# AdaLN, causal attention and expert layers: the causal mask moved from a TensorE product into VectorE's row maximum, and one normalisation moved to GpSimd

**Profile.** How to read it: one execution, slowest core, us unless ns; L and a number is a source line. 1 busy time by engine, 2 the same in 40 slices (tenths; PEclk the granted TensorE clock), 3 DMA queues, 4 the chain that set the end, 5 groups by cost and what they waited for, 6 DMA issues and landing times.

```text
span 1118.5 us, 21024 instructions
## 1 busy us (share of the span) xinstructions
PE 1064.6 (95%) x5812; PEld 858.1 (77%) x5812; DVE 817.3 (73%) x1800; ACT 648.3 (58%) x1328; POOL 539.8 (48%) x606
## 2 busy tenths in 40 slices
PE   5999999999999999999999999988999999999998
PEld 4787877777877778778777787776777777787886
DVE  5678777677787767777768777768777777777664
ACT  2566665466666556666646666655556555556554
POOL 4444443544444444444354544425655555555654
PEclk9899999999999999999999999999999999999999
DMA  8000000000000000000000000000000000000000
GB/s 275 2 0 0 0 0 1 1 0 0 0 0 0 0 0 0 0 0 0 0 0 1 0 0 0 19 1 1 1 10 1 10 9 0 9 10 1 10 10 10
DMA packets 12741, 10.74 MB, mean 10 GB/s; under 512 B 2048, under 2 KB 11808, under 8 KB 12320
## 3 DMA queue, kind: packets, MB, share of 16 engines
q1 hardware_dynamic: 12704, 10.30, 3.0%
HBM read 8.20 MB, written 2.10 MB: 9 GB/s over the span
## 4 chain that ended last, share of the span: by engine, by line
PE 75%; DVE 12%; issue 6%; ACT 3%; POOL 2%; DMA 1%; SPq 0%; DVEq 0%; ACTq 0%; POOLq 0%
PE mixed L329 20%; PE turned L1166 11%; PE scores L329 8%; PE turned L329 7%; PE scores L1155 6%; PE scores L1152 6%; PE scores L1156 5%; PE project L329 5%; DVE nmax L564 3%; DVE probs L850 2%; PE scores L1313 2%; PE scores L1154 1%; POOL pT_hl L493 1%; DVE probs L854 1%; ACT probs L939 1%
## 5 line engine op out<-in xcount | busy, mean ns | idle before, releaser
L329 PE MATMUL mixed<-pT_hl,v_hl 128*128 128x512 f32 (+3 forms) x1152 | 289.2, 368 | 0.6 <-DVE pT_hl L582 0.6
L947 ACT ACTIVATE pT_hl<-turned 128x512 fp32r<-128x512 f32 (+3 forms) x384 | 187.2, 489 | 173.0 <-PE turned L1166 173.0
L422 POOL TENSOR_SCALAR probs<-probs,rtotal 128x512 f32<-128x512 f32 (+6 forms) x224 | 164.6, 739 | 187.4 <-DVE rtotal L569 187.4
L493 POOL TENSOR_TENSOR pT_hl<-probs,pT_hl 128x512 fp32r<-128x512 f32 x136 | 175.8, 1293 | 147.4 <-ACT pT_hl L1043 147.1
L582 DVE TENSOR_TENSOR pT_hl<-turned,pT_hl 128x512 fp32r<-128x512 f32 (+3 forms) x384 | 209.3, 552 | 47.8 <-ACT pT_hl L947 42.2
L564 DVE TENSOR_REDUCE nmax<-scores 128x1 f32<-128x512 f32 (+7 forms) x256 | 192.5, 753 | 70.3 <-PE scores L1156 70.1
L939 ACT ACTIVATE probs<-scores,nmax 128x512 f32<-128x512 f32 (+7 forms) x256 | 189.3, 740 | 81.7 <-DVE nmax L564 81.7
L1166 PE MATMUL turned<-eye,probs 128*128 128x128 f32 x1152 | 190.5, 279 | 8.6 <-DVE pT_hl L582 3.0
L329 PEld LDWEIGHTS mixed<-pT_hl,v_hl 128*128 128x128 f32 x1152 | 179.1, 190 | 21.6 <-DVE pT_hl L582 8.8
L1166 PEld LDWEIGHTS turned<-eye,probs 128*128 128x128 f32 x1152 | 136.5, 141 | 54.4 <-issue 18.5
L850 DVE SCALAR_TENSOR_TENSOR probs<-scores,b,probs 128x512 f32<-128x512 f32 x128 | 95.8, 749 | 81.4 <-PE scores L329 70.3
(11 more groups left out here) (138 smaller groups left out, 1435.3 us busy)
## 6 DMA issues: line engine op xcount, KB each, us to landing
x<-in_L_attn_x_dram SPq DMA_DIRECT2D x4, 512.0 KB, 7.5
out_dram<-x SPq DMA_DIRECT2D x8, 256.0 KB, 2.3
w<-in_L_ffn_Wg_dram SPq DMA_DIRECT2D x1, 1024.0 KB, 7.0
w<-in_L_ffn_Wu_dram SPq DMA_DIRECT2D x1, 1024.0 KB, 7.3
w<-in_L_ffn_Wd_dram SPq DMA_DIRECT2D x1, 1024.0 KB, 9.0
wq<-in_L_attn_Wq_dram SPq DMA_DIRECT2D x1, 512.0 KB, 5.4
peT<-in_pe_dram SPq DMA_DIRECT2D x1, 512.0 KB, 5.4
qT<-in_L_attn_Wo_dram SPq DMA_DIRECT2D x1, 512.0 KB, 6.5
```

The lines of the kernel that those rows point to most:

```text
L329: mm = pe.matmul(to, left[a], right[c], start=first and n == 0, stop=last and n == 2)
L422: pool.tensor_scalar(probs[:, at], probs[:, at], rtotal[:, i:i + 1], 1.0, ALU.mult, ALU.mult)\
L493: pool.tensor_tensor(act_hl[:, LO, z, :], hf[:, r, :], f32(act_hl[:, HI, z, :]), ALU.subtract)\
L947: act.activation(pT_hl[:, HI, s % RING, at], turned[s % 2][:, at], ACT.Copy).then_inc(p_high, 1)
```

**Old kernel.**

| | before |
|---|---|
| median of 3 runs | 1120.12 us (1119.33 to 1120.92) |
| the profiled execution's own time | 1120.33 us |
| its span in the profile | 1118.5 us |
| TensorE (PE) busy over the span | 1064.6 us, 95% |
| VectorE (DVE) busy | 817.3 us, 73% |
| ScalarE (ACT) busy | 648.3 us, 58% |
| GpSimd (POOL) busy | 539.8 us, 48% |
| granted TensorE clock, mean | 0.993 |
| window 75 to 475 us, attention (142 rows, that is 17.75 heads, and two changes of sequence): PE, DVE, ACT, POOL busy | 391.11, 302.37, 243.82, 182.12 us |
| same window: idle of the PE queue that a score's wait on the exponential ended | 4.2 us, 16 times |
| same window: bf16 mask products | 142 of 230 ns each |

**Task.**

```python
q = (x @ Wq + bq).reshape(B, T, 8, 128)
kv = x @ Wkv + bkv
k, v = kv[..., :128], kv[..., 128:]
q = q + pe ; k = k + pe                       # sinusoidal positions
scores = einsum('bhqd,bkd->bhqk', q, k) / sqrt(128)
scores = where(causal, scores, finfo.min)
probs = softmax(scores, axis=-1)
attn = einsum('bhqk,bkd->bhqd', probs, v)
out = concat_heads(attn) @ Wo
x = x + gate * out
```

**Patch.** The mask product, its two operands and VectorE's row-4 normalisation go. "max" becomes one tensor_tensor_reduce: it reads the scores from PSUM and a bf16 row of zeros that ends in the mask, writes the negated masked scores as f32 into SBUF (for rows 0 to 6 the place of that row's probabilities, for row 7 the buffer yT), and gives the minimum of those as the negated maximum. "exp" reads that SBUF copy with scale -1. A score now waits for the max, and no longer for the exponential, of the row two places earlier. GpSimd normalises all eight rows. The order lists of the four engines are written anew. The routing weights' buffer weight4 now shares the probabilities' memory.

```diff
 PE_A = [("project", 0), ("turn", 0), ("apply_prev", 10), ("apply_prev", 11), ("score", 6), ("turn", 1), ("score", 5),
-        ("apply", 0), ("turn", 2), ("apply", 1), ("score", 4), ("turn", 3), ("apply", 2)]
-PE_B = [("score", 3), ("apply", 3), ("score", 2), ("turn", 4), ("turn", 5), ("project", 1), ("score", 1), ("turn", 6),
-        ("apply", 4), ("score", 0), ("turn", 7), ("apply", 5), ("turn", 8), ("apply", 6), ("turn", 9), ("apply", 7),
-        ("score", 7), ("turn", 10), ("apply", 8), ("turn", 11), ("apply", 9)]
-
-
-DVE_A = [("query", 0), ("inverse", 7), ("low", 0), ("out_prev", 1), ("max", 6), ("low", 1), ("max", 5),
-         ("inverse", 6), ("low", 2), ("max", 4), ("low", 3), ("inverse", 5), ("max", 3), ("inverse", 4), ("norm", 4)]
-DVE_B = [("out", 0), ("max", 2), ("inverse", 3), ("low", 4), ("inverse", 2), ("max", 1), ("low", 5), ("query", 1),
-         ("max", 0), ("inverse", 1), ("low", 6), ("inverse", 0), ("low", 7), ("low", 8), ("low", 9), ("max", 7),
-         ("low", 10), ("low", 11)]
-
-ACT_A = [("exp", 7), ("high", 0), ("out_prev", 1), ("high", 1), ("exp", 6), ("high", 2), ("exp", 5), ("high", 3),
+        ("turn", 2), ("score", 4), ("apply", 0), ("turn", 3), ("apply", 1), ("apply", 2)]
+PE_B = [("score", 3), ("score", 2), ("apply", 3), ("score", 1), ("turn", 4), ("turn", 5), ("project", 1),
+        ("score", 0), ("turn", 6), ("apply", 4), ("turn", 7), ("apply", 5), ("turn", 8), ("apply", 6), ("turn", 9),
+        ("score", 7), ("apply", 7), ("turn", 10), ("turn", 11), ("apply", 8), ("apply", 9)]
+
+
+DVE_A = [("query", 0), ("low", 0), ("out_prev", 1), ("max", 6), ("inverse", 7), ("max", 5), ("low", 1),
+         ("inverse", 6), ("low", 2), ("max", 4), ("low", 3), ("inverse", 5), ("inverse", 4), ("max", 3)]
+DVE_B = [("max", 2), ("out", 0), ("max", 1), ("low", 4), ("inverse", 3), ("low", 5), ("query", 1), ("low", 6),
+         ("low", 7), ("max", 0), ("inverse", 2), ("inverse", 1), ("low", 8), ("low", 9), ("inverse", 0), ("low", 10),
+         ("low", 11), ("max", 7)]
+
+ACT_A = [("high", 0), ("out_prev", 1), ("exp", 7), ("high", 1), ("exp", 6), ("high", 2), ("exp", 5), ("high", 3),
          ("exp", 4)]
-ACT_B = [("out", 0), ("exp", 3), ("high", 4), ("exp", 2), ("high", 5), ("exp", 1), ("high", 6), ("exp", 0),
-         ("high", 7), ("high", 8), ("high", 9), ("high", 10), ("high", 11)]
-
-POOL_A = [("weights", 0), ("query", 0), ("norm", 7), ("norm", 6), ("norm", 5)]
-POOL_B = [("norm", 3), ("norm", 2), ("query", 1), ("norm", 1), ("norm", 0)]
+ACT_B = [("out", 0), ("exp", 3), ("high", 4), ("high", 5), ("exp", 2), ("high", 6), ("high", 7), ("exp", 1),
+         ("high", 8), ("exp", 0), ("high", 9), ("high", 10), ("high", 11)]
+
+POOL_A = [("weights", 0), ("query", 0), ("norm", 7), ("norm", 6), ("norm", 5), ("norm", 4)]
+POOL_B = [("query", 1), ("norm", 3), ("norm", 2), ("norm", 1), ("norm", 0)]
 NEXT_HEAD = {("score", 7), ("max", 7), ("project", 0), ("project", 1), ("query", 0), ("query", 1), ("weights", 0)} | {
     (w, i) for w in ("score", "max", "exp", "inverse", "norm") for i in range(4)}
...
         x = sb("x", [P, BATCH * BLOCKS, P])
         eye = sb("eye", [P, P])
-        eye_b = sb("eye_b", [P, P], BF16)
         mask = sb("mask", [P, P])
-        mask_b = sb("mask_b", [P, P], BF16)
+        mask_row = sb("mask_row", [P, TOKENS], BF16)
         mod = sb("mod", [P, BATCH, 6])
         cur = sb("cur", [P, 6])
         wq = sb("wq", [P, HEADS, P])
...
         top_sum = sb("top_sum", [P, BLOCKS])
         top_eps = sb("top_eps", [P, BLOCKS])
         top_inv = sb("top_inv", [P, BLOCKS])
-        weight4 = sb("weight4", [P, BLOCKS, P])
         ln_mod = sb("ln_mod", [P, 2])
...
         gs = probs[:, 0:2 * HALF].rearrange("p (r t) -> p r t", r=2)
         prod = probs[:, 2 * HALF:4 * HALF].rearrange("p (r t) -> p r t", r=2)
         hf = probs[:, 4 * HALF:6 * HALF].rearrange("p (r t) -> p r t", r=2)
+        weight4 = probs[:, 6 * HALF:8 * HALF].rearrange("p (k n) -> p k n", k=BLOCKS)
         act_hl = pT_hl
         routing = peT[:, :].rearrange("p (j k e) -> p j k e", j=4, k=BLOCKS)
         lg, aff, rest, chosen = [routing[:, j] for j in range(4)]
...
         exp_done = sem("exp_done")
         inverted = sem("inverted")
         normed = sem("normed")
-        normed_last = sem("normed_last")
         p_turned = sem("p_turned")
         p_high = sem("p_high")
         p_split = sem("p_split")
...
             return [ap[(slice(None), part) + at] for part in (HI, LO)]
+        def minus_scores(i):
+
+            if i == BLOCKS - 1:
+                return yT[:, :, :].rearrange("p u t -> p (u t)")
+            return probs[:, PROB_AT[i]:PROB_AT[i + 1]]
+
         def is_first(t):
             return isinstance(t, int) and t == 0
...
             pool.tensor_scalar(wkv_hl[:, HI, :], wkv[:], 1.0, 1.0, ALU.mult, ALU.mult).then_inc(pool_setup, 1)
             pool.wait_ge(pool_setup, 2)
             pool.tensor_tensor(wkv_hl[:, LO, :], wkv[:], f32(wkv_hl[:, HI, :]), ALU.subtract).then_inc(pool_setup, 1)
-            pool.tensor_scalar(eye_b[:], eye[:], 1.0, 1.0, ALU.mult, ALU.mult)
-            pool.tensor_scalar(mask_b[:], mask[:], 1.0, 1.0, ALU.mult, ALU.mult).then_inc(pool_setup, 1)
+            pool.memset(mask_row[:, 0:TOKENS - P], 0.0)
+            pool.tensor_scalar(mask_row[:, TOKENS - P:], mask[:], 1.0, 1.0, ALU.mult, ALU.mult).then_inc(pool_setup, 1)
             def weights(n, h):
...
             def maximum(n, i):
                 k = PLACE[i]
-                dve.wait_ge(score_mm, BLOCKS * n + k + 1)
+                wait_apart(dve, x_first, 16, (score_mm, BLOCKS * n + k + 1))
                 at = slice(score_at(i), score_at(i) + P * (i + 1))
-                dve.tensor_reduce(nmax[:, i:i + 1], scores[k % 2][:, at], AX_X, ALU.max, negate=True)\
-                    .then_inc(max_done, 1)
+                dve.tensor_tensor_reduce(minus_scores(i), scores[k % 2][:, at], mask_row[:, TOKENS - P * (i + 1):],
+                                         -1.0, -MASKED, ALU.add, ALU.min, nmax[:, i:i + 1]).then_inc(max_done, 1)
             def inverse(n, i):
                 dve.wait_ge(exp_done, BLOCKS * n + PLACE[i] + 1)
                 dve.reciprocal(rtotal[:, i:i + 1], total[:, i:i + 1]).then_inc(inverted, 1)
-
-            def norm(n, i):
-
-                dve.wait_ge(inverted, BLOCKS * n + PLACE[i] + 1)
-                at = slice(PROB_AT[i], PROB_AT[i + 1])
-                dve.tensor_scalar(probs[:, at], probs[:, at], rtotal[:, i:i + 1], None, ALU.mult)\
-                    .then_inc(normed_last, 1)
             def low(n, s):
                 u, j = STEPS[s]
...
                         continue
                     if what == "max":
                         maximum(m, i)
-                    elif what == "norm":
-                        norm(m, i)
                     elif what == "inverse":
                         inverse(m, i)
                     elif what == "query":
...
             def exponent(n, i):
                 k = PLACE[i]
                 act.wait_ge(max_done, BLOCKS * n + k + 1)
-                at = slice(score_at(i), score_at(i) + P * (i + 1))
-                act.activation(probs[:, PROB_AT[i]:PROB_AT[i + 1]], scores[k % 2][:, at], ACT.Exp,
-                               bias=nmax[:, i:i + 1], accum_out=total[:, i:i + 1]).then_inc(exp_done, 1)
+                act.activation(probs[:, PROB_AT[i]:PROB_AT[i + 1]], minus_scores(i), ACT.Exp,
+                               bias=nmax[:, i:i + 1], scale=-1.0, accum_out=total[:, i:i + 1]).then_inc(exp_done, 1)
             def high(n, s):
                 u, j = STEPS[s]
...
                 k, u = PLACE[i], i // 4
                 pe.wait_ge(q_split, CREDIT + 2 * n + u + 1)
                 if wait:
-                    pe.wait_ge(exp_done, BLOCKS * n + k - 1)
+                    pe.wait_ge(max_done, BLOCKS * n + k - 1)
                 start, width = score_at(i), P * (i + 1)
                 bank = scores[k % 2]
                 for c in ((0, width),) if width <= HALF else ((0, width // 2), (width // 2, width)):
                     q, kk = hl(qT_hl, slice(P * i, P * (i + 1))), hl(kT_hl, slice(*c))
                     to = bank[:, start + c[0]:start + c[1]]
                     pe.matmul(to, q[HI], kk[HI], start=True, stop=False)
-                    if c[1] == width:
-                        pe.matmul(bank[:, start + width - P:start + width], eye_b[:], mask_b[:], start=False, stop=False)
                     pe.matmul(to, q[HI], kk[LO], start=False, stop=False)
                     mm = pe.matmul(to, q[LO], kk[HI], start=False, stop=True)
                 mm.then_inc(score_mm, 1)
             def turn(n, s):
                 u, j = STEPS[s]
-                pe.wait_ge(normed, (BLOCKS - 1) * n + (4, 7)[u])
-                if u == 1:
-                    pe.wait_ge(normed_last, n + 1)
+                pe.wait_ge(normed, BLOCKS * n + 4 * (u + 1))
                 pe.wait_ge(p_split, CREDIT + NSTEP * n + s - 1)
```

**Forecast.** The prediction took TensorE to bound the attention stage: 1120 - 31 (mask product) - 4 (earlier release) + 7 (waits from a busier VectorE) = 1092 us, with a range from 1068 to 1114 us.

**Outcome.** The edit saved 3.2% of the run time.

| | before | changed |
|---|---|---|
| median | 1119.8 us (4 runs) | 1083.52 us (1082.53 to 1086.91, 4 runs) |
| span in the profile | 1118.5 us | 1081.5 us |
| PE, DVE, ACT, POOL busy over the span | 1064.6, 817.3, 648.3, 539.8 us | 1028.3, 801.4, 645.1, 565.4 us |
| one head in the middle of a sequence (start of row 7's maximum to the next) | 20.38 us | 19.46 us |
| last head of one sequence to the first of the next | 41.56 us | 38.56 us |

The ratio is 0.968, with a 95% interval of 0.9658 to 0.9702: 36 us less. The times of row 7's maxima tell where it went. From the first of the first sequence to its last it is 141.90 us before and 135.31 us after, 6.6 us less; the other three sequences give 6.1, 6.0 and 5.2 us, and the three changes of sequence 3.0 us each. That is 33 of the 37 us of span. The rest, 4 us, lies at the two ends.

What follows compares the result with a forecast made beforehand.

Steps and rivals of the forecast that it cites:

- TensorE bounds the attention stage, and the chain of waits stays on it: Attention stage: TensorE is busy 391 of the 400 us between 75 and 475 us and holds the chain; a head takes 20.0 us.
- The mask product costs 0.12 us a row, 31 us in all: TensorE's score rows: dropping the product saves 0.12 us a row, 0.96 us a head, 31 us over 32 heads.
- The earlier release of the buffers gives at most 8 us: Score released by the max, not the exponential: some 8 us at most over the stage; 4 us entered the sum.
- VectorE pays, from 17.0 to 17.7 us a head, and 5 to 10 us come back as waits: VectorE: loses 0.55 us of normalisation, gains 1.2 us for eight maxima; over 90% busy, so later results return 5 to 10 us.
- GpSimd takes the fifth row with room to spare: GpSimd takes over the fifth normalisation easily, being busy 182 of 400 us.
- The way to the other side: Maximum 0.4 us a row slower: VectorE bounds at 19.7 us a head, ending near 1136 us; slower by over 0.2% had 0.13.
- the 7 us: Term added back in the forecast's sum for waits on VectorE's later low halves and maxima, expected at 5 to 10 us.

**Why the prediction had the direction and nearly the size, with three terms wrong.**

The forecast was 1092 us, within 1068 to 1114; measured were 1083.52 us against 1119.8. The 36 us have two causes of nearly one size: taking the mask product off TensorE gave 17 to 18 us, and the earlier release of the score buffers together with the new order of work gave about 19 us.

- **TensorE bounds the attention stage, and the chain of waits stays on it.** Right in the main: its busy time and the head's period fell by nearly the same, 0.94 and 0.92 us. But in the kernel before, the chain leaves it for 1.92 of a head's 20.38 us, over row 4's maximum and exponential, and what is taken off TensorE beside that stretch shortens nothing.
- **The mask product costs 0.12 us a row, 31 us in all.** This term was mis-sized. The 0.12 us a row are there, but they were counted for all eight rows and as if every piece of the chain were firm. With the product alone left out of the kernel before (and so with no mask at all), the time fell by 17.6 us and the head by 0.50 us, not 0.96 us; with it alone put back into the changed kernel, the time rose by 17.3 us and the head by 0.52 us. In the first pair the product of one row stands beside the chain, and two waits grow by 0.14 us each: the score that needs a buffer which the row two places earlier still holds, and the transposes that need a low half, become due earlier while their releasers do not. Before the change the product filled part of that wait. In the second pair two rows stand beside the chain and one wait of 0.25 us opens.
- **The earlier release of the buffers gives at most 8 us.** This step failed, and it hid the larger half of the gain. It priced the release by the idle time that the old lists showed (4.2 us in 400), and gave the new order of work no term. With everything of the change but the removal of the product, the kernel took 1100.82 us, 18.7 us less than before. The release and the lists are worth little or less than nothing by themselves: the kernel before with the new lists alone took 1208.15 us, the changed kernel with the old lists 1115.56 us, and the changed kernel with a score that waits again for the exponential 1179.34 us. Together they let TensorE run rows 2 and 1 of the next head while row 4's softmax is on its way. In the old order, with row 2's score no longer held back, it came to the transposes that need row 4 too early, and stood there for 0.94 us a head (0.73 us with the row normalised on VectorE). Of these 18.7 us some 9 come from the heads within a sequence and 7 from the three changes of sequence (39.2 against 41.56 us each); the new lists with the old wait shortened these too, to 39.9 us, so that part does not need the release, and what makes it was not traced.
- **VectorE pays, from 17.0 to 17.7 us a head, and 5 to 10 us come back as waits.** Wrong. Its busy time fell from 15.84 to 15.34 us a head (the 17.0 us held a share of the changes of sequence). The new maximum takes the reduction's 692 ns at 512 columns and 1224 ns at 1024, so the write of the row costs nothing that shows. The read of the minimum, put at 0.1 us as an estimate, takes 83 ns, most of it under the end of the operation: beside the 0.55 us of the normalisation that went, eight reads add 0.05 us of busy time. The waits that did come back are those of the second point; two of them opened with the old maximum too, once the product was left out, so they came from TensorE's speed and not from VectorE's load.
- **GpSimd takes the fifth row with room to spare.** Right for its load (10.4 of 19.5 us a head), but not for its place: with the old lists TensorE waited 0.94 us a head for that row, and moving it back to VectorE gave some 5 us. The new list puts row 1's score in between, and then the wait is gone.
- **The way to the other side**, a maximum 0.4 us slower a row that makes VectorE the bound, did not come: the new one is slower by its 83 ns read at most.

So the measured 36 us are two halves: 17 to 18 us from the product's removal from TensorE, shown from both sides, and about 19 us from a new order of work and the early release of the score buffers, of which the shorter heads need both at once. The forecast had 31 - 7 = 24 us for the first, with the 7 us put down to the wrong engine, and 4 us for the second: two errors of opposite sign. That the sum came within 9 us of the measurement is in good part luck.

**What to carry to other kernels.**

Time taken off the bounding engine is worth its full size only up to the next thing that it waits for; look in the chain for waits that are just met, and expect them to open. Look also for stretches in which the chain leaves that engine: work taken off beside them gives nothing. Idle time under the present order says little about what an earlier release is worth, since the order was written around the late one: ask which work could then fill a latency, and price the release and the order together, as one change. A test of one alone can point the wrong way: here the new order without the release cost 89 us against the kernel before, and the whole change without the new order left 4 of the 36 us.

**What the runs showed of the hardware that was not expected.**

- A VectorE operation that adds a bf16 row from SBUF to an f32 row from PSUM, writes the f32 result to SBUF and keeps a minimum took as long as the plain reduction from PSUM: 1224 and 1224 ns at 1024 columns, 1081 and 1081 ns at 896, 692 and 692 ns at 512. The read of the minimum is a second instruction of 83 ns.
- ScalarE's exponential was slower when it read from SBUF, with a scale of -1, than from PSUM without one: 713 against 681 ns at 512 columns, 833 against 794 ns at 640, 1141 against 1115 ns at 1024. The Trainium skill, "Perfetto Trace Analysis", section "Optimizing Scalar/DVE Operations", puts the access overhead of ScalarE at about 93 ns on SBUF and 51 ns on PSUM; the trace agrees in sign, with 26 to 39 ns at these three widths. The two reasons, place and scale, were not taken apart.
- With the new lists on the old maximum the granted clock fell to 0.93 in some heads and was 1.00 in others, in one run; between its two levels of 1.2 and 2.4 GHz 0.93 is a mean over the stretch. The head at 1.00 that stands below had 2.9 us of idle time in all in front of its scores, and the clock fell in the one behind it. The head at 1.00, then one at 0.93:

```profile
80.33:103.61 23.28, 20.40 (x123) 16.52 (x122) 16.20 (x35) 12.95 (x30) 9.63 (x13) 1.00 0.00 0
103.61:127.83 24.22, 21.97 (x123) 17.76 (x122) 16.40 (x34) 13.06 (x30) 9.63 (x13) 0.93 0.00 0
```

The head at 0.93 took 0.94 us more. So a part of that kernel's 89 us is the clock. The changed kernel with the wait on the exponential idled 3.2 us a head and kept a mean clock of 0.995; why the one fell and the other did not stays open.
